# Pairing the low-key products of attention scores on separate halves of TensorE's rows

## The diff under test

The low half of the turned keys is written on all 128 rows instead of 64 rows with zeros below, and the memset goes. A new tile `qx` holds the turned queries' high halves on rows 64 to 127. In four of the five groups the product with the low keys is taken out of the group's own run. It is issued for two groups together, after the second of them: one on rows 0 to 63 with `qr`, the other on rows 64 to 127 with `qx`. The semaphores of these groups are raised by those products. ScalarE makes four copies of 64 rows for a unit instead of three.

```diff
--- before.py
+++ after.py
@@ -209,6 +209,7 @@
 
         qc = carve(4 * SEQ).rearrange("p (s h t) -> p s h t", s=2, h=2)
         qr = carve(2 * SEQ).rearrange("p (h t) -> p h t", h=2)
+        qx = carve(2 * SEQ).rearrange("p (h t) -> p h t", h=2)
         p_hi = [carve(BANK) for _ in range(NG)]
         p_lo = [carve(BANK) for _ in range(NG)]
         o_split = carve(4 * SEQ).rearrange("p (s n h t) -> p s n h t", s=2, n=2, h=2)
@@ -245,7 +246,7 @@
              "picked_made", "counted", "share_made", "padding_made", "placed", "first_known", "tables_made",
              "share_put", "up_done", "silu_done", "hid_turned", "gated", "mult_done", "hid_high", "hid_low",
              "scale_step", "scale_made", "y_done", "y_evicted", "cat_high", "cat_low", "moe_added")
-        sems("k_zeroed", "cap_filled", "cap_made", "one_made", "proj_done", "ckv_high", "proj_taken", "kr_done",
+        sems("cap_filled", "cap_made", "one_made", "proj_done", "ckv_high", "proj_taken", "kr_done",
              "lat_turned", "lat_high", "lat_low", "head_done", "head_high", "head_low", "wr_high", "wr_low",
              "rot_done", "cosine_done", "rot_copied", "sine_done", "rot_turned", "qr_high", "qr_low",
              "q_done", "q_high", "q_low", "scores_done", "exps_done", "clipped", "p_high", "p_low0", "p_low",
@@ -524,10 +525,7 @@
 
             for k in range(CH):
                 split_job(0, k, slot0[:, 0, k, :], slot0[:, 1, k, :])
-            pool.wait_ge(on["job_low"], CH)
             pool.wait_ge(on["lat_turned"], NT)
-            pool.memset(krot[DR:P, 1, :].bitcast(F32), 0.0).then_inc(on["k_zeroed"], 1)
-            pool.wait_ge(on["k_zeroed"], 1)
             for o in range(1, NE):
                 need = pool.value_load(job_tab[0:1, 1, o:o + 1], min_val=NT, max_val=NBK)
                 slot = nc.values_load(job_tab[0:1, 2, o:o + 1], engines=POOL_ONLY, min_val=0, max_val=SLOT,
@@ -798,8 +796,9 @@
                 if u:
                     act.wait_ge(on["scores_done"], NG * u)
                 act.activation(qr[up, 0, :], rot[up, :], ACT.Copy)
-                act.activation(qr[dn, 1, :], rot[dn, :], ACT.Copy)
-                act.activation(qr[up, 1, :], rot[dn, :], ACT.Copy).then_inc(on["qr_high"], 1)
+                act.activation(qx[dn, 1, :], rot[dn, :], ACT.Copy).then_inc(on["qr_high"], 1)
+                act.activation(qr[up, 1, :], rot[dn, :], ACT.Copy)
+                act.activation(qx[dn, 0, :], rot[up, :], ACT.Copy).then_inc(on["qr_high"], 1)
 
             def head_weights(p, h, n):
                 act.wait_ge(on["head_done"], head_turn[p, h, n])
@@ -952,7 +951,7 @@
                 dve.wait_ge(on["lat_high"], t + 1)
                 dve.tensor_tensor(ckvt[:, 1, cols], bank[:, 0:P], ckvt[:, 0, cols].bitcast(F32), ALU.subtract)
                 dve.tensor_tensor(cq[:, 1, cols], bank[:, P:2 * P], cq[:, 0, cols].bitcast(F32), ALU.subtract)
-                dve.tensor_tensor(krot[0:DR, 1, cols], bank[0:DR, 2 * P:3 * P], krot[0:DR, 0, cols].bitcast(F32),
+                dve.tensor_tensor(krot[:, 1, cols], bank[:, 2 * P:3 * P], krot[:, 0, cols].bitcast(F32),
                                   ALU.subtract).then_inc(on["lat_low"], 1)
 
             def projections():
@@ -1235,6 +1234,7 @@
                 dve.wait_ge(on["rot_copied"], u + 1)
                 if u:
                     dve.wait_ge(on["qr_low"], u)
+                    dve.wait_ge(on["qr_high"], 2 * u)
                 dve.tensor_tensor(rot[:], rot_raw, cos_t[:], ALU.mult).then_inc(on["cosine_done"], 1)
 
             rotary_weights(0)
@@ -1244,9 +1244,9 @@
 
             def rotate_low(u):
                 up, dn = slice(0, DR), slice(DR, P)
-                dve.wait_ge(on["qr_high"], u + 1)
+                dve.wait_ge(on["qr_high"], 2 * u + 1)
                 dve.tensor_tensor(qr[dn, 0, :], rot[up, :], qr[up, 0, :].bitcast(F32), ALU.subtract)
-                dve.tensor_tensor(qr[dn, 1, :], rot[dn, :], qr[dn, 1, :].bitcast(F32), ALU.subtract).then_inc(
+                dve.tensor_tensor(qr[dn, 1, :], rot[dn, :], qx[dn, 1, :].bitcast(F32), ALU.subtract).then_inc(
                     on["qr_low"], 1)
 
             def head_weights(p, h, n):
@@ -1576,27 +1576,39 @@
                 product(pe, ring.bank("query", u, h),
                         split3(m[:, 0, :], m[:, 1, :], cq[:, 0, toks], cq[:, 1, toks])).then_inc(on["q_done"], 1)
 
-            def scores(u, groups):
+            def scored(u, g):
+
                 p, b = units[u]
+                bank, off = ring.bank("scores", u, g), 0
+                for k, q0, n in GROUPS[g]:
+                    yield (slice(b * SEQ + k * P, b * SEQ + (k + 1) * P), slice(q0, q0 + n),
+                           bank[:, off:off + 2 * n].rearrange("p (h t) -> p h t", h=2))
+                    off += 2 * n
+
+            def scores(u, g):
+
                 pe.wait_ge(on["lat_low"], NT)
-                pe.wait_ge(on["k_zeroed"], 1)
                 pe.wait_ge(on["q_low"], 2 * u + 2)
-                for g in groups:
-                    pieces = GROUPS[g]
-                    bank = ring.bank("scores", u, g)
-                    ring_bank_free(pe, "scores", u, g)
-                    off = 0
-                    for k, q0, n in pieces:
-                        keys = slice(b * SEQ + k * P, b * SEQ + (k + 1) * P)
-                        toks = slice(q0, q0 + n)
-                        part = bank[:, off:off + 2 * n].rearrange("p (h t) -> p h t", h=2)
-                        product(pe, part, split3(ckvt[:, 0, keys], ckvt[:, 1, keys], qc[:, 0, :, toks],
-                                                 qc[:, 1, :, toks]), last=False)
-                        pe.wait_ge(on["qr_low"], u + 1)
-                        made = product(pe, part, [(krot[:, 0, keys], qr[:, :, toks]),
-                                                  (krot[:, 1, keys], qr[:, :, toks])], first=False)
-                        off += 2 * n
+                ring_bank_free(pe, "scores", u, g)
+                for keys, toks, part in scored(u, g):
+                    product(pe, part, split3(ckvt[:, 0, keys], ckvt[:, 1, keys], qc[:, 0, :, toks],
+                                             qc[:, 1, :, toks]), last=False)
+                    pe.wait_ge(on["qr_low"], u + 1)
+                    pe.wait_ge(on["qr_high"], 2 * u + 2)
+                    pairs = [(krot[:, 0, keys], qr[:, :, toks])]
+                    if g == 2:
+                        pairs.append((krot[:, 1, keys], qr[:, :, toks]))
+                    made = product(pe, part, pairs, first=False, last=g == 2)
+                if g == 2:
                     made.then_inc(on["scores_done"], 1)
+
+            def low_keys(u, one, other):
+
+
+                for g, rows, q in ((one, slice(0, DR), qr), (other, slice(DR, P), qx)):
+                    for keys, toks, part in scored(u, g):
+                        pe.matmul(part, krot[rows, 1, keys], q[rows, :, toks], start=False, stop=True).then_inc(
+                            on["scores_done"], 1)
 
             def output(u):
                 p, b = units[u]
@@ -1657,10 +1669,15 @@
                 head_weights(0, h, 1)
                 query(0, h)
             for u, (p, b) in enumerate(units):
-                scores(u, (0, 1))
+                scores(u, 0)
+                scores(u, 1)
+                low_keys(u, 0, 1)
                 if u + 1 < NU:
                     rotate(u + 1)
-                scores(u, (2, 3, 4))
+                scores(u, 2)
+                scores(u, 3)
+                scores(u, 4)
+                low_keys(u, 3, 4)
                 if u + 1 < NU:
                     query(u + 1, 0)
                     query(u + 1, 1)
```

## The computation

```python
# B = 4, S = 512, 16 heads, head width 128, rotary width 64, latent width 128
c_Q = x @ W_DQ.T
q_C = (c_Q @ W_UQ.T).reshape(B, S, H, D_H).transpose(0, 2, 1, 3)
q_R = rope((c_Q @ W_QR.T).reshape(B, S, H, D_HR).transpose(0, 2, 1, 3), pos)
q = jnp.concatenate([q_C, q_R], axis=-1)
c_KV = x @ W_DKV.T
k_C = (c_KV @ W_UK.T).reshape(B, S, H, D_H).transpose(0, 2, 1, 3)
k_R = jnp.broadcast_to(rope(x @ W_KR.T, pos)[:, None], (B, H, S, D_HR))
k = jnp.concatenate([k_C, k_R], axis=-1)
v = (c_KV @ W_UV.T).reshape(B, S, H, D_H).transpose(0, 2, 1, 3)
scores = jnp.clip(jnp.einsum('bhqd,bhkd->bhqk', q, k), -80.0, 80.0)
scores = jnp.where(causal[None, None], scores, -jnp.inf)
weights = jax.nn.softmax(scores / jnp.sqrt(jnp.float32(d_qk)), axis=-1)
out = jnp.einsum('bhqk,bhkd->bhqd', weights, v).transpose(0, 2, 1, 3).reshape(B, S, H * D_H) @ W_O.T
```

## The kernel as it stood

| what | before |
|---|---|
| median time of three runs | 1353.98 us |
| the profiled execution's own time | 1354.13 us |
| its span | 1352.4 us |
| granted TensorE clock, mean | 0.997 |
| PE busy (instructions) | 1313.1 us, 97% (6553) |
| PEld busy, weight loads | 1085.1 us, 80% (6553) |
| DVE busy | 741.2 us, 55% (1365) |
| ACT busy | 620.2 us, 46% (1146) |
| POOL busy | 629.5 us, 47% (534) |
| share of PE in the chain that ended last | 88% |
| share of POOL in that chain | 6% |
| POOL memset of the keys' zeros (L529), once, from 221.0 us | 1.811 us |

### One profiled run, no edit

One profiled execution on the slowest core, in us unless ns is written; L12 is line 12 of the kernel. 1 busy time (PEld: TensorE's weight loads), 2 busy tenths in 40 slices (PEclk: granted clock), 3 DMA queues, 4 the chain that ended last, 5 costly groups with the idle time before them and its releaser, 6 DMA issues.

```text
span 1352.4 us, 21141 instructions
## 1 busy us (share of the span) xinstructions
PE 1313.1 (97%) x6553; PEld 1085.1 (80%) x6553; DVE 741.2 (55%) x1365; ACT 620.2 (46%) x1146; POOL 629.5 (47%) x534
## 2 busy tenths in 40 slices
PE   5999999999999999999998999999999999999998
PEld 3778888778888888888886788888888888888887
DVE  6361165232222222222224678888888888788876
ACT  6421143222222222222225566666676667667664
POOL 5125584994060003200001476677666776676553
PEclk9999999999999999999999899999999999999999
DMA  8125552664241213311115124323242323322012
GB/s 274 54 106 199 191 182 77 184 185 133 64 148 56 63 53 105 108 50 62 59 37 179 39 46 79 76 44 82 39 92 46 72 62 64 76 40 61 17 47 95
DMA packets 72953, 123.25 MB, mean 91 GB/s; under 512 B 10960, under 2 KB 19280, under 8 KB 72848
## 3 DMA queue, kind: packets, MB, share of 16 engines
q1 hardware_dynamic: 42000, 60.49, 15.5%
q0 software_dynamic: 11312, 27.23, 9.3%
q10 hardware_dynamic: 19536, 34.17, 7.7%
HBM read 74.41 MB, written 39.05 MB: 84 GB/s over the span
## 4 chain that ended last, share of the span: by engine, by line
PE 88%; POOL 6%; DVE 2%; issue 1%; DMA 1%; ACT 1%; POOLq 0%; SPq 0%; ACTq 0%; DVEq 0%
PE bank L48 79%; PE bank L1648 4%; POOL slots L523 3%; PE bank L1440 2%; POOL slots L521 2%; PE bank L1381 1%; PE bank L1557 1%; DMA rows_b<-in_x 1%; PE bank L1367 0%; DMA rot_sin<-sum_b 0%; POOL slots L467 0%; DVE stats L886 0%; PE bank L1501 0%; POOL store_a L529 0%; POOLq L523 0%
## 5 line engine op out<-in xcount | busy, mean ns | idle before, releaser
L48 PE MATMUL bank<-store_b,store_a 128*128 128x512 f32 (+1 forms) x1536 | 324.6, 363 | 6.7 <-DVE store_b L1249 3.2
L48 PE MATMUL bank<-slots,x_turned 128*128 x1296 | 324.2, 399 | 6.1 <-POOL slots L523 3.9
L48 PEld LDWEIGHTS bank<-store_b,store_a 128*128 128x128 f32 x1536 | 255.0, 190 | 60.3 <-issue 8.7
L48 PEld LDWEIGHTS bank<-slots,x_turned 128*128 128x128 f32 x1296 | 235.8, 188 | 66.9 <-issue 22.9
L932 DVE TENSOR_TENSOR hid_t<-bank,hid_t 128x512 fp32r<-128x512 f32 x70 | 48.4, 691 | 357.7 <-ACT hid_t L651 357.7
L48 PE MATMUL bank<-slots,hid_t 128*128 (+1 forms) x840 | 208.6, 397 | 3.4 <-DVE hid_t L932 3.4
L48 PEld LDWEIGHTS bank<-slots,hid_t 128*128 128x128 f32 x840 | 153.5, 188 | 34.8 <-DVE hid_t L932 2.1
L48 PE MATMUL bank<-store_b 128*128 128x512 f32 x768 | 179.4, 389 | 0.0
L48 PEld LDWEIGHTS bank<-store_b 128*128 128x128 f32 x768 | 144.1, 188 | 29.9
L521 POOL CAST slots<-staging 128x512 f32 (+1 forms) x84 | 51.5, 613 | 182.0 <-PE bank L48 180.2
L825 ACT ACTIVATE p_store<-bank 128x512 f32<-128x512 f32 x160 | 95.6, 598 | 85.9 <-PE bank L48 84.4
(11 more groups left out here) (204 smaller groups left out, 1825.3 us busy)
## 6 DMA issues: line engine op xcount, KB each, us to landing
staging<-in_w SPq DMA_DIRECT2D x56, 256.0 KB, 2.8
sorted_y<-y_store ACTq DMA_DIRECT2D x54, 256.0 KB
rows<-sorted_x ACTq DMA_DIRECT2D x51, 260.0 KB, 2.7
rot_sin<-sum_b SPq DMA_DIRECT2D x128, 64.0 KB, 2.0
staging<-in_wg SPq DMA_DIRECT2D x28, 256.0 KB, 2.8
shared_y<-y_store ACTq DMA_DIRECT2D x16, 256.0 KB
raw<-in_wot SPq DMA_DIRECT2D x16, 256.0 KB, 2.8
acc<-in_x SPq DMA_DIRECT2D x16, 256.0 KB, 5.4
```

Source lines behind the costliest of these rows:

```text
L48: made = pe.matmul(out, a, b, start=first and n == 0, stop=last and n == len(pairs) - 1, skip_group_check=onto)
```

## Measured

The kernel now needs 0.77% more time.

The kernel with the change takes 1364.94 us (median of six runs, 1362.36 to 1365.87) against 1354.05 us before (six runs). The ratio is 1.0077 with a 95% interval of 1.0064 to 1.0090: 10.9 us slower.

The account below looks back on a forecast made before the run. The prediction took TensorE to bound the attention part: 1354 us, plus 15 for 64 pairs at +0.24 us each, less 2 of small gains, gave 1367 us, range 1340 to 1384.

Parts of the forecast that it names:

- TensorE sets the end in attention: Attention, 760 to 1340 us: TensorE busy for all 580 us, so whatever its queue gains or loses appears in the time.
- the extra ScalarE copy and the later exponents fit in idle time: Attention: ScalarE, busy for 390 of 580 us, takes both in its idle time.
- The two halves of a pair stream at the same time: Low-key pairs in attention: if so, one step of 0.227 us is saved 64 times, 14.5 us.
- Entering and leaving cost more than is saved: Around each low-key pair: 0.92 us against 0.68 for three plain steps, +0.24 us, 64 times +15 us.
- The cost goes with the visits: Attention, lone-product test: about 0.41 us fixed per visit to 64 rows, 128 visits 52 us, about 1406 us.
- Small gains of 2 us: GpSimd's splits lose the 1.8 us memset; turned queries' low halves start one ScalarE copy earlier; about 2 us together.
- The strongest way to the other side: Attention pairs: halves overlap fully, switches hidden, 1354 - 14.5 - 2, about 1338 us; any faster result was given 0.21.

Follow-up runs that it names:

- the one later visit: Kernel with all four 64-row low-key products in one visit per unit, that visit moved behind the next unit's rotary queries: 1365.74 us, ratio 1.0079.

## Review

### Why the prediction was right

I forecast 1367 us, a slowdown of 13 us, and measured was one of 10.9 us. **The main cause is the fixed price of leaving TensorE's 128-row use for 64 rows and coming back, 64 times: about 0.41 us for each such visit, against the 0.227 us that a pair saves by running its two products side by side.** With the same order of work on all 128 rows the kernel took 1352.5 us. 64 x 0.19 us over that is 1364.6, and 1364.9 was measured.

- *TensorE sets the end in attention, so all of it lands in the time; the extra ScalarE copy and the later exponents fit in idle time.* Right. TensorE stayed busy for all of the 580 us looked at, and +10.3 us of the span's +11.6 lie in the 30 unit periods behind the second unit. With the copy and the later exponents kept and the 64-row products put back on all 128 rows, nothing was lost (1352.5 us).
- *The two halves of a pair stream at the same time.* Right. With both products of a pair on the same half the kernel took 1378.5 us, 13.5 us more than with the change, near one step of 0.227 us for each of 64 pairs (14.5). The Trainium skill (TensorE: Matmul & The Clock Gate, Measured speedup vs the span model) gives the span of packed products as that of one, and about 4 ns for each further tile. The trace agrees: the two products of a pair start 2 to 5 ns apart, and a pair holds the engine for 0.43 to 0.44 us and a lone 64-row product for 0.42 to 0.43.
- *Entering and leaving cost more than is saved.* Right, and close in size: 0.32 us to the pair was forecast and 0.31 measured; 0.46 us from the pair to the next full product (its unhidden load, the streaming and the late start) and 0.44 measured; 0.14 us on leaving and 0.12 measured. The sum for a pair was +0.24 us and came out at +0.19: the forecast's 0.92 us was 0.05 too much, 64 x 0.05 = 3 us. Weight loads of full-width products that came late rose from 86 to 150, one more for each of the 64 visits. The forecast took its terms from transposes on 16 rows, and nothing ahead of the result showed that they hold for 64 rows; that they did to 0.05 us is in part luck. The Trainium skill (TensorEngine Tiling (Array Packing), Key Properties) says that changing the mode drains TensorE. The trace fits it, as the pair's first weight load starts only 0.31 us after the last full product has started. That is still 0.08 us ahead of the end that the profile models for that product, so an empty engine is not shown.
- *The cost goes with the visits.* Right. With every 64-row product alone, 128 visits, the kernel took 1411.7 us, and its ordinary units showed 0.415 us for each visit. With each pair issued twice in its visit it took 1377.4 us, and the second pair cost only its step.
- *Small gains of 2 us: the memset gone and the queries' low halves earlier.* Partly wrong, and this is the step that failed. The memset's 1.8 us did not shorten anything that the traces show. GpSimd's next split started at 222.58 us instead of 224.20, but TensorE's block behind the splits started at 303.28 us instead of 303.25. Before the change TensorE had waited 0.73 us for GpSimd there. After it, it did not wait there, but had waited 0.81 us for GpSimd one round earlier, at 294.03, and was busy without a gap from there to 303.28. The earlier low halves did help: weight loads had waited 16 times for them before (7.7 us), and with the change twice (1.6 us). Some of the periods before were up to 0.3 us longer than those on full rows in the new order, 569.1 against 567.9 us over 30 periods. That is 1.2 us, and with the memset back the kernel was faster than before by 1.4 us, with no change in TensorE's work. So the times add up: -1.4 us there and +12.5 us by the pairs, where -2 and +15 were forecast.
- *The strongest way to the other side, 1338 us if the switches were hidden.* It asked for hidden switches, and they are never hidden: in 64 of 64 visits the weight load engine had been idle ahead of a pair with nothing that the profile shows to wait for, 23.4 us together.

What stays open: two pairs in one visit for each unit would about break even (18.48 us a unit against 18.52), but no kernel here reached that end-to-end. The two that did it took 1362.6 and 1365.7 us, the first by waits for a bank (and 1.6 us of a lower clock in its last 24 products), the second by fewer of these, new waits for the queries' low halves, and about 4.5 us of a lower clock. What TensorE does in the 0.41 us of a visit beyond the late weight loads is not shown, and no run here varied the number of columns or the type of the operands.

### What to carry to other kernels

Two products of 64 rows on separate halves of TensorE do run in the time of one, but that pays only if the visit to 64 rows holds enough of them. Here, with products of 512 columns, a visit cost 0.41 us and each pair in it saved 0.227, so one pair loses and two break even; count the changes of row use, not the products. To gather products into one visit ties more banks to one moment, so price the wait for the latest of those banks before the change is made, and look for the wait that a later place of the visit makes in its stead. A place in the kernel's own trace that already changes its rows, as the 16-row transposes here, can give the price in advance: it gave 0.92 us where 0.87 was measured.

### What the runs showed of the hardware

- A 64-row weight load took 183 ns and a 128-row one 188, so half the rows make it hardly shorter. A lone 64-row product with 512 columns held the engine for 0.42 us, nearly twice a full-width step.
- Alternating between the two halves within one visit (each pair issued twice) costs nothing: four products took 0.73 us, as did two on the same half.
- TensorE's granted clock fell now and then in stretches where the engine had been busy without a gap: its mean was 0.91 over 20 us in the kernel with lone products, and 0.92 over a unit with the one later visit. Within them it was 0.50 for a few us (from 832.5 to 835.5 us in the latter kernel), the level of 1.2 GHz instead of 2.4. With one visit for each unit, the 24 products that end the kernel took 7.31 us in such a stretch, and 5.73 in the kernels before and after the change. In the latter two no unit from the second to the last has one. The few units concerned took 1.5 to 3.0 us more, enough to blur differences of some tenths of a per cent. What sets it off is not shown.
